# Causal attention: where V's products stand in a step, and a lag of 12 units

### What does this kernel compute?

```python
q = (x @ Wq.T).reshape(b, n, h, hd).transpose(0, 2, 1, 3)
k = (x @ Wk.T).reshape(b, n, h, hd).transpose(0, 2, 1, 3)
v = (x @ Wv.T).reshape(b, n, h, hd).transpose(0, 2, 1, 3)
scores = jnp.einsum('bhqd,bhkd->bhqk', q, k) / jnp.sqrt(jnp.float32(hd))
causal = jnp.tril(jnp.ones((n, n), dtype=bool))
scores = jnp.where(causal, scores, jnp.float32(-jnp.inf))
attn = jax.nn.softmax(scores, axis=-1)
ctx = jnp.einsum('bhqk,bhkd->bhqd', attn, v)
ctx = ctx.transpose(0, 2, 1, 3).reshape(b, n, h * hd)
return ctx @ Wo.T + bo
```

### What was edited?

`weigh` is called ahead of the second pass and takes the unit three back, not one back. LAG goes from 11 to 12. The copy of bank 6 comes one unit later in ScalarE's loop, and the output transposes and `normalise` one unit later in theirs.

```diff
--- before.py
+++ after.py
@@ -126,7 +126,7 @@
 
 UNITS = 5
 NU = UNITS * QUADS
-LAG = 11
+LAG = 12
 RING = 8
 STACKED = (slice(0, 2), slice(2, PAIRS))
 
@@ -655,7 +655,7 @@
                 act.wait_ge(sem("av_psum"), b + 1)
                 nc.scalar.copy(VA[:, b * TB:(b + 1) * TB, :, 0:HD].rearrange("p t h d -> p (t h) d"),
                                split(bank(6 + b), HD)).then_inc(sem("va_ready"), 1)
-            for n in range(NU + LAG + 1):
+            for n in range(NU + LAG + 2):
                 m = n - LAG
                 if n >= 8 and (n - 8) % UNITS == 0 and (n - 8) // UNITS < QUADS:
 
@@ -670,7 +670,7 @@
                         act.wait_ge(sem("pv_done"), weighed(m - RING))
                     nc.scalar.activation(probabilities(m), banks(place2(m)).rearrange("p a b -> p (a b)"),
                                          ACT.Exp, scale=SCALE).then_inc(sem("aexp_ready"), 1)
-                if UNITS <= m <= NU and m % UNITS == 0:
+                if UNITS < m <= NU + 1 and m % UNITS == 1:
 
                     g = m // UNITS - 1
                     act.wait_ge(sem("pv_done"), 3 * (g + 1))
@@ -994,11 +994,11 @@
 
             block_keys(1)
             block_values(1)
-            for n in range(NU + LAG + 8):
+            for n in range(NU + LAG + 9):
                 if n < NU:
                     head_maxima(n)
-                if n >= LAG + 7 and (n - LAG - 7) % UNITS == 0 and (n - LAG - 7) // UNITS < QUADS:
-                    normalise((n - LAG - 7) // UNITS)
+                if n >= LAG + 8 and (n - LAG - 8) % UNITS == 0 and (n - LAG - 8) // UNITS < QUADS:
+                    normalise((n - LAG - 8) // UNITS)
             layer_norm(3, attn_residual(3, 2))
 
 
@@ -1461,12 +1461,12 @@
                     transpose_maxima((n - 8) // UNITS)
                 if n < NU:
                     first_pass(n)
+                if 0 <= m - 3 < NU and (m - 3) % UNITS in (1, 3, 4):
+                    weigh(m - 3)
                 if 0 <= m < NU:
                     second_pass(m)
-                if 0 <= m - 1 < NU and (m - 1) % UNITS in (1, 3, 4):
-                    weigh(m - 1)
-                if m >= 7 and (m - 7) % UNITS == 0 and (m - 7) // UNITS < QUADS:
-                    transpose_outputs((m - 7) // UNITS)
+                if m >= 8 and (m - 8) % UNITS == 0 and (m - 8) // UNITS < QUADS:
+                    transpose_outputs((m - 8) // UNITS)
             attention_tail(3)
```

### Where does the old version spend its time?

The page is one execution under the profiler, slowest core; times in us unless marked ns, Lnnn a source line. Parts: engine busy times, 40 slices in busy tenths (PEclk is TensorE's granted clock), DMA queues, the critical chain, the costliest instruction groups (busy, mean ns, idle before and its releaser), DMA issues.

```text
span 280.0 us, 4799 instructions
## 1 busy us (share of the span) xinstructions
PE 195.4 (70%) x1908; PEld 120.7 (43%) x1908; DVE 172.9 (62%) x428; ACT 118.9 (42%) x184; POOL 82.4 (29%) x124
## 2 busy tenths in 40 slices
PE   8899996788845055833788888897777998224560
PEld 3699982544631042511334444443354636111340
DVE  0523368473669896566966877871128534889894
ACT  3711024044256503520157766778753261217652
POOL 8134017952620456901322122122004100410002
PEclk9975599599965655885569999999999999857555
DMA  6990000000000000689690000000000000000002
GB/s 190 380 214 21 0 4 0 0 2 2 0 0 1 1 0 4 225 145 226 184 125 1 3 4 4 4 1 3 4 2 0 2 2 0 0 0 0 2 1 75
DMA packets 12246, 12.84 MB, mean 46 GB/s; under 512 B 1552, under 2 KB 11280, under 8 KB 12224
## 3 DMA queue, kind: packets, MB, share of 16 engines
q1 hardware_dynamic: 11712, 12.44, 18.4%
q0 software_dynamic: 512, 0.10, 0.2%
HBM read 8.77 MB, written 3.67 MB: 44 GB/s over the span
## 4 chain that ended last, share of the span: by engine, by line
PE 40%; DVE 33%; DMA 7%; POOL 6%; ACT 6%; issue 5%; SPq 2%; POOLq 0%; DVEq 0%; ACTq 0%
PE ps L1440 7%; DMA KU<-bounceK 3%; DVE stats L724 3%; PE ps L1418 2%; PE ps L1245 2%; DVE negm L977 2%; PE ps L1118 2%; POOL rstd L443 2%; DMA K<-in_consts 2%; DVE negm L980 2%; DMA QS<-NSTA 2%; PE ps L1234 2%; DVE hmax L919 2%; DVE X L738 2%; ACT X L539 2%
## 5 line engine op out<-in xcount | busy, mean ns | idle before, releaser
L443 POOL TENSOR_TENSOR rstd<-varp,half 128x4 f32<-128x4 f32 x12 | 12.2, 1020 | 89.9 <-DVE varp L732 89.9
L671 ACT ACTIVATE HH<-ps 128x1024 f32<-128x1024 f32 x20 | 20.4, 1023 | 15.1 <-PE ps L1374 15.1
L1389 PE MATMUL ps<-KU,QS 48*128 48x512 bf16 (+3 forms) x128 | 17.8, 346 | 10.8 <-DMA KU<-bounceK 9.1
L975 DVE TENSOR_REDUCE negm<-ps 128x2 f32<-128x1024 f32 x16 | 19.2, 1218 | 9.4 <-PE ps L1374 9.4
L671 ACT ACTIVATE KU<-ps 128x1024 f32<-128x1024 f32 x20 | 20.2, 1027 | 9.6 <-PE ps L1374 9.6
L1374 PE MATMUL ps<-cornerB,pickrowsB 64*128 64x128 bf16 (+1 forms) x320 | 22.4, 220 | 0.0
L1418 PE MATMUL ps<-QS,KU 51*128 51x512 bf16 (+3 forms) x128 | 15.9, 311 | 7.0 <-DVE negm L980 4.5
L539 ACT ACTIVATE X<-RES,nbias,rstd 128x128 f32<-128x128 f32 x24 | 9.9, 481 | 25.0 <-POOL nbias L446 25.0
L527 POOL DMA_DIRECT2D QS<-NSTA x16 | 9.3, 582 | 33.7 <-ACT NSTA L666 33.7
L1374 PEld LDWEIGHTS ps<-cornerB,pickrowsB 64*128 64x128 bf16 x320 | 15.7, 104 | 8.0 <-issue 2.5
L1092 PE MATMUL ps<-identB 128*128 128x512 bf16 x64 | 16.4, 379 | 0.0
(11 more groups left out here) (243 smaller groups left out, 477.9 us busy)
## 6 DMA issues: line engine op xcount, KB each, us to landing
QS<-bounceQ SPq DMA_DIRECT2D x4, 288.0 KB, 6.1
KU<-bounceK SPq DMA_DIRECT2D x4, 288.0 KB, 7.6
K<-in_consts SPq DMA_DIRECT2D x1, 836.0 KB, 12.5
W<-in_wT SPq DMA_DIRECT2D x1, 832.0 KB, 8.5
bounceQ<-scratch SPq DMA_DIRECT2D x2, 384.0 KB, 5.8
bounceK<-scratch SPq DMA_DIRECT2D x2, 384.0 KB, 6.1
R<-in_rows SPq DMA_DIRECT2D x1, 704.0 KB, 9.4
XTQ<-in_xT SPq DMA_DIRECT2D x1, 512.0 KB, 3.4
```

The source lines that it names most:

```text
L443: power = nc.gpsimd.tensor_tensor(rstd[:, sl], varp[:, sl], half[:, sl], ALU.pow)
L671: nc.scalar.activation(probabilities(m), banks(place2(m)).rearrange("p a b -> p (a b)"), ACT.Exp, scale=SCALE).then_inc(sem("aexp_ready"), 1)
L975: last = nc.vector.tensor_reduce(negm[:, t0 + 3, h:h + 2], s, AX.X, ALU.max, negate=True)
L1389: mm(s[:, u, at:at + P * (i + 1)], QS[rows, pair, tile(t0 + i)], KS[rows, pair, t0 * P:(t0 + i + 1) * P], start=at == 0, stop=False, skip_ ...
```

### How long did it take before?

| | before |
| --- | --- |
| time, median of 3 runs | 285.0 us (282.31 to 285.08) |
| profiled execution: its time, its span | 281.84 us, 280.0 us |
| TensorE busy | 195.4 us (70%) |
| VectorE busy | 172.9 us (62%) |
| ScalarE busy | 118.9 us (42%) |
| GpSimd busy | 82.4 us (29%) |
| mean granted TensorE clock | 0.807 |
| exponentials (L671), 40 | 40.6 us, 1023 to 1027 ns each |
| V's products (L1440) | 26.9 us |

### What happened to the run time?

| | before | after |
| --- | --- | --- |
| median | 283.65 us (281.72 to 285.08, 4 runs) | 273.99 us (271.62 to 276.99, 4 runs) |
| profiled execution: time, span | 281.84 us, 280.0 us | 276.99 us, 275.1 us |

A forecast was written before the change was run, and what follows sets the result against it. TensorE was to bound a mixed group at 7.2 to 7.4 us, the vector engine (about 6.7 us) just under. Groups -6.7, front about +1.2, drain about -1 gave -6.5 us: 278.5 us, range 275.5 to 282.5.

The forecast's parts named there:

- The direction: Whole kernel: faster by over 1% at 0.83; within 1% at 0.13; slower by over 1% at 0.04.
- this mechanism: Causal attention: output transposes in a step without a V product, so normalise no longer starves; V's products precede second passes.
- The group: Five units with both passes running: 8.67 us falls to 7.2 to 7.4 us; 1.2 us saved over 5.6 groups, -6.7 us.
- 1.45 us of waits: TensorE's waits per mixed group: 0.95, 0.32 and about 0.2 us, leaving its own work at about 7.2 us.
- The extra step at the front: Start of causal attention: larger lag splits one mixed step into first pass alone and second pass alone, about +1.2 us.
- The tail: Drain: V product's 0.82 us wait for the exponential goes; group from 7.2 to near 6.3 us, about -1 us.
- the twelfth step: Drain: twelve steps instead of eleven, because of the larger lag, cost nothing.
- The bound: Drain: ScalarE, at 1.03 us an exponential with its two copies, bounds a group near 6.3 us.
- The lag as a mere price: Larger lag counted only as extra steps: about +1.2 us at the front, nothing in the drain.
- The opposing way: Exponentials up to 1 us later; if ScalarE's copy holds bank pairs, 1.45 us of waits return, leaving 286 us.

### Why the prediction missed, and why the kernel is faster

The main cause: before, TensorE and the vector engine waited for each other once a group of five units. The output transposes stood behind a V product and a second pass, `normalise` waited 0.93 us for them, the next maximum started late, and TensorE waited 0.95 us for that. Moving only the transposes and `normalise` a unit later, into a step without a V product, took causal attention from 84.3 to 80.3 us. Setting V's products between the passes, in the otherwise whole change, is worth 1.9 us. The last 1.7 us of the 7.6 belong to the longer lag, to taking V's product three units back and to the later copy of bank 6; no run parts these three. Together, four groups in the middle went from 34.87 us to 30.23 us for the same 30 us of TensorE work.

The direction and this mechanism were predicted. The size was not: 278.5 us was forecast with 275.5 to 282.5 as the range, and the medians were 273.99 and 273.96 us. Point by point:

- **The group.** Forecast: 1.2 us saved of 8.67 us, down to 7.2 to 7.4 us, bound by TensorE. It came to 7.59 us, 1.07 us saved; bound by TensorE is right (idle 0.25 us of 30.23). TensorE's own work was sized 0.3 us too small (7.2 us), by subtracting 1.45 us of waits. Of these only 0.95 us stood ahead of products; 0.32 and 0.2 us stood ahead of weight loads, which overlap the products, and the products were idle 1.2 us a group in all (4.78 us over four). The busy time of the window, 30.09 us for four groups, gives 7.52 us at once. Over the 5.6 groups in which both passes run this is -6.0 us, not -6.7.
- **The extra step at the front.** Forecast: +1.2 us, because the larger lag (the units by which the second pass runs behind the first) turns one step with both passes into a step of first pass alone. This is the step that failed. Beside the groups' 6.0 us and the tail's 0.8 us, the rest of causal attention became 0.8 us shorter instead. Two pairs of runs show the front by itself: with only the lag made 12, the transposes of the maxima at unit 18 come 27.1 us after the first product, as before; with all else changed they come after 28.3 us at lag 11 and after 25.8 us at lag 12. The vector engine sets the pace at the start in both kernels: its maxima run back to back until 141.5 us, whether TensorE adds a second pass or not, so a step of first pass alone took no time of its own. And unit 18 is reached 1.4 us sooner with less done: three V products stand ahead of it before, one after. It came sooner although the granted clock was lower: from unit 13 to unit 18 it was 0.82 before and 0.58 after, and the first V product took 1.93 us, against 1.77 before. What was put off lengthened nothing later: the tail is 18.4 us, and 18.5 us with the lag at 11.
- **The tail.** Forecast: about -1 us, with the twelfth step free. Measured from the last first-pass product it is 0.8 us shorter, and the twelfth step is free (18.5 us with the lag at 11). The size held, its reason only in part: V's products no longer wait for exponentials, but moving the output transposes and `normalise` alone, with V products still one unit back and waiting, shortened the tail by 1.1 us already. The bound did not hold: output transposes there stand 6.0, 5.5 and 4.6 us apart, under the 6.3 us set for ScalarE, which takes exponentials 0.92 us apart when they follow directly, not 1.03, and has no NSTA copy left.
- **The lag as a mere price.** The forecast counted lag 12 only as an extra step. With all else changed and the lag at 11, the kernel took 277.96 us and a group 8.75 us, because the rows of maxima reached the second pass too late; copying the rows ahead of bank 6 on ScalarE took 3.3 us of that back in causal attention. Alone, lag 12 made the kernel 0.7 per cent slower (0.1 to 1.4). It pays only when the rest has made a group short.
- **The opposing way.** Exponentials that start later might hold the bank pairs. There are such waits, about 0.2 us each and 1.6 us in all, on weight loads ahead of a first pass; TensorE's idle time of 0.25 us over four groups shows that they cost next to nothing.

The terms add up to -7.6 us in causal attention, against -6.5 us forecast. That alone would not have left the range: 285.0 less 7.6 is 277.4 us. The difference of the medians is larger, 9.7 and 10.2 us. Outside causal attention, where the code is the same, the two traces differ by 0.2 us; but that part took 192.8 to 198.1 us over all the traces taken, and the profiled execution of before (281.84 us) was 1.8 us faster than its median, while the changed kernel's (274.04 us) was at its median. The remaining 2 us or more thus lie between executions and no trace places them; their cause is open. The forecast was also counted from 285.0 us, a median that more runs brought to 283.65 us, 1.35 us lower. A gain of 7.6 us lies inside the interval of the ratio (7.2 to 13.4 us at 283.65 us).

### What carries over to other kernels?

When two engines alternate, find the step in which a third task (here `normalise`) is queued ahead of what the other engine needs, and let its input come in a step with little else; this was half of the gain and needed no buffer. Size the floor from the busy time of a window over several repeats, not by subtracting waits, of which those ahead of weight loads overlap the products. And when a lag is changed together with an order, look at what its distance covers: a path through ScalarE, GpSimd and a DMA of 4.7 us was hidden by four short units and not by three.

### What did the runs show of the hardware?

A 6 KB transfer issued from GpSimd landed after 1.7 us by the median. Of the pair that a group needs, with the lag at 11, one landed after 1.7 us and the other, issued 0.57 us behind it, after 3.2 or 3.3 us in three groups running; in the mixed stretch of the whole change none took over 2.0 us. What held the later one up no run shows. The first V product, at a granted clock of 0.50, took 1.77 us, and the same shape 1.07 us at 1.00. Run to run, the part of the program that no experiment touched moved by up to 5.3 us, more than most of the effects here; only cuts inside the traces told them apart.
